# Boundary sums of V with 128 contraction rows, turned rows added last, two stores in place of four

### What does this kernel compute?

```python
x = x + _L0_conv_ref(_ln_c(x), w_qkv, b_qkv, w_proj, b_proj)
t = _to_tokens(x)
t = t + _L0_ffn_ref(_ln_t(t), router_w, w1, b1, w2, b2)
# in _L0_conv_ref
attn = softmax(einsum('bhnc,bhnlc->bhnl', q, k_w)) * mask_w
out = einsum('bhnl,bhnlc->bhnc', attn, v_w)
out = out @ w_proj.T + b_proj
# in _L0_ffn_ref, per expert e
h = gelu(tokens @ w1[e] + b1[e]); y = h @ w2[e] + b2[e]
out = out + combine[:, e:e + 1] * y
```

### Which lines change?

The sums contract over all 128 rows. The rows beyond the live ones are made zero in the selecting operand: a new table `alive` in the constants, and four operands `slots[j]` that POOL multiplies out at the end of the main loop, in a part of `qrot` that is free by then. The sum with j = 0 opens the accumulation; `turned_back(k)` closes it, behind the four sums, with a semaphore `nat_done` for which `attend` waits. The waits for the bank move from `turned_back` to the first sum. Each pair of stores to the two DRAM copies becomes one store whose source is read twice with a step of zero. `prb` is zeroed in full, 8 columns more.

```diff
+    t["alive"] = p[:, None] // 8 < NCC - np.arange(HC)[None]
...
+        slots = [v(qrot, L + j * C, (1, C)) for j in range(VGROUPS)]
...
             def turn_out(a, z, done):
-                for i in range(2):
-                    sp.dma_start(dv(frd, i * C * L + a * Q, (L, C), (1, (z - a) * Q)), frot[:, a * Q:z * Q]).then_inc(done, 16)
+                sp.dma_start(dv(frd, a * Q, (L, C), (C * L, 2), (1, (z - a) * Q)),
+                             v(wide, a * Q, (0, 2), (1, (z - a) * Q))).then_inc(done, 16)
...
-            gp.memset(kx, 0.0).then_inc(S["kx_zero"], 1)
+            gp.memset(prb[:], 0.0).then_inc(S["kx_zero"], 1)
...
                 if i == SZ - 1:
+                    for j in range(VGROUPS):
+                        gp.tensor_tensor(v(qrot, L + j * C, (TW, VGROUPS), (1, TW)),
+                                         cv("slot_of", (0, VGROUPS), (1, TW), off=24 - 8 * j),
+                                         cv("alive", (VGROUPS, VGROUPS), (0, TW), off=j), ALU.mult
+                                         ).then_inc(S["slots_ready"], 1)
...
             def turned_back(k):
-                if k < 2:
-                    pe.wait_ge(S["masked"], SZ)
-                    pe.wait_ge(S["o_used"], SZ)
-                else:
-                    pe.wait_ge(S["att_nat"], (1, 3)[k - 2])
                 pe.wait_ge(nat_in[k], 16 * len(TURNED[k]))
-                mm(bank(NATB[k], (1, Q)), cv("perm"), v(sbd, k * Q, (1, Q)), start=True, stop=False, skip_group_check=True)
+                mm(bank(NATB[k], (1, Q)), cv("perm"), v(sbd, k * Q, (1, Q)), start=False, stop=True, skip_group_check=True
+                   ).then_inc(S["nat_done"], 1)
...
+                pe.wait_ge(S["slots_ready"], VGROUPS)
+                if j == 0 and k < 2:
+                    pe.wait_ge(S["masked"], SZ)
+                    pe.wait_ge(S["o_used"], SZ)
+                elif j == 0:
+                    pe.wait_ge(S["att_nat"], (1, 3)[k - 2])
                 for m in range(members(j)):
-                    n8 = live(j + VGROUPS * m)
-                    src = v(slabs, late_buf(n) + m * Q, (1, Q), parts=n8) if late else v(pr[n & 1], m * Q, (1, Q), parts=n8)
-                    last = mm(bank(NATB[k], (1, Q), parts=TW, p0=TW * m), cv("slot_of", (1, TW), off=24 - 8 * j, parts=n8), src,
-                              start=False, stop=(j + VGROUPS * (m + 1) >= HC - 1 and j >= 2), skip_group_check=True)
+                    src = v(slabs, late_buf(n) + m * Q, (1, Q)) if late else v(pr[n & 1], m * Q, (1, Q))
+                    last = mm(bank(NATB[k], (1, Q), parts=TW, p0=TW * m), slots[j][:, TW * m:TW * (m + 1)], src,
+                              start=(j == 0), stop=False, skip_group_check=True)
...
             def attend(k):
-                dve.wait_ge(S["vused_late"], vlate(k, VGROUPS - 1) + 1)
+                dve.wait_ge(S["nat_done"], k + 1)
```

More of the change, by code:

```diff
@@ L285, in program @@
             kh_zero kh_copied eb_red av_done o_used fd_ready
-            late_mats rot_first rot_out eb_perm eb_out vprod vprod_late vused vused_late rden rexp_ready r_nat rn_out att_nat
+            late_mats slots_ready rot_first rot_out nat_done eb_perm eb_out vprod vprod_late vused vused_late rden rexp_ready r_nat rn_out att_nat
             xb_ready cen_ready cen_sq cen_out cen_var cen_std cen_rstd rstd_wide tokens logit_ready route second
@@ L538, in _ @@
             sp.wait_ge(S["inj_ready"], SZ)
-            sp.wait_ge(S["rot_first"], 32)
+            sp.wait_ge(S["rot_first"], 16)
             turn_in(0)
-            sp.wait_ge(S["rot_out"], 32)
+            sp.wait_ge(S["rot_out"], 16)
             for k in range(1, NQ):
@@ L1181, in _ @@
             rn_rows(1)
-            turned_back(0)
             vsum(0, 0)
             vsum(0, 1)
-            turned_back(1)
             vsum(0, 2)
             vsum(0, 3)
+            turned_back(0)
             x_part(0)
@@ L1198, in _ @@
             vsum(1, 3)
+            turned_back(1)
             pe.wait_ge(S["w_late"], 16 * 7)
@@ L1201, in _ @@
             up(0, 1)
-            turned_back(2)
             vsum(2, 0)
@@ L1228, in _ @@
             vsum(2, 3)
+            turned_back(2)
             step(0, 3)
             eb_rows(3)
-            turned_back(3)
             step(0, 4)
@@ L1237, in _ @@
             vsum(3, 3)
+            turned_back(3)
             step(0, 6)
```

### What does the profiler show before the change?

The page is one execution under the profiler, slowest core; times in us unless marked ns, Lnnn a source line. Parts: engine busy times, 40 slices in busy tenths (PEclk is TensorE's granted clock), DMA queues, the critical chain, the costliest instruction groups (busy, mean ns, idle before and its releaser), DMA issues.

```text
span 521.8 us, 16704 instructions
## 1 busy us (share of the span) xinstructions
PE 459.8 (88%) x7018; PEld 291.2 (56%) x7018; DVE 305.1 (58%) x763; ACT 275.8 (53%) x485; POOL 214.8 (41%) x263
## 2 busy tenths in 40 slices
PE   4999936599999999999999999669987994999697
PEld 2799914377766777776667776521322451255343
DVE  2330456399998999998888997422234238015233
ACT  2320248588898989999999786210101130034232
POOL 9303260567665655666667673570201005001000
PEclk9775558699999999999999999876856697579989
DMA  6089886456576657666565448770000000000520
GB/s 197 8 287 254 228 290 204 154 191 203 203 222 197 206 180 259 210 206 208 188 199 182 160 163 225 214 221 9 0 1 0 0 2 0 0 16 1 190 83 28
DMA packets 38760, 75.53 MB, mean 145 GB/s; under 512 B 9460, under 2 KB 25733, under 8 KB 37869
## 3 DMA queue, kind: packets, MB, share of 16 engines
q1 hardware_dynamic: 37822, 72.95, 44.4%
q0 software_dynamic: 144, 1.31, 0.7%
q10 hardware_dynamic: 720, 0.22, 0.2%
HBM read 44.08 MB, written 29.26 MB: 141 GB/s over the span
## 4 chain that ended last, share of the span: by engine, by line
PE 80%; issue 6%; DVE 5%; DMA 4%; POOL 2%; ACT 2%; SPq 0%; DVEq 0%; POOLq 0%; ACTq 0%
PE ps L966 19%; PE ps L1058 10%; PE ps L989 9%; PE ps L1011 7%; PE ps L971 6%; PE ps L1161 4%; PE ps L1116 4%; PE ps L931 3%; PE ps L992 3%; PE ps L924 3%; PE ps L997 2%; DVE prb L1429 1%; DMA slabs<-combd 1%; PE ps L887 1%; PE ps L1069 1%
## 5 line engine op out<-in xcount | busy, mean ns | idle before, releaser
L966 PE MATMUL ps<-slabs 128*32 128x401 f32 x528 | 118.9, 515 | 21.2 <-POOL slabs L596 18.6
L966 PE MATMUL ps<-prb,slabs 128*32 128x401 f32 x494 | 115.3, 519 | 0.0
L1355 DVE CUSTOM_DVE_ANT_0 scn<-ps,con 128x401 f32<-128x401 f32 x120 | 64.9, 571 | 31.9 <-PE ps L971 31.7
L770 ACT ACTIVATE exb<-scn,lowest 128x401 f32<-128x401 f32 x120 | 74.2, 621 | 10.6 <-DVE lowest L1355 10.4
L971 PEld LDWEIGHTS ps<-con,slabs 128*32 128x32 f32 x960 | 42.6, 112 | 48.9 <-issue 48.2
L1345 DVE COPY_PREDICATED slabs<-con,zt 128x1152 f32<-128x1152 int32 x41 | 66.7, 1626 | 0.1
L589 POOL TENSOR_TENSOR slabs<-con,qrot 128x192 f32<-128x192 f32 (+4 forms) x67 | 31.3, 471 | 81.4 <-DVE slabs L1345 76.8
L971 PE MATMUL ps<-con,slabs 128*32 128x128 f32 x960 | 62.2, 278 | 0.1
L759 ACT ACTIVATE prb<-slabs 64x1169 f32<-64x1169 f32 x40 | 47.2, 1180 | 13.6 <-DVE slabs L1345 13.0
L989 PE MATMUL ps<-con,exb 128*128 128x128 f32 x360 | 49.3, 281 | 1.0 <-issue 0.5
L1011 PE MATMUL ps<-pm,slabs 128*32 128x78 f32 (+19 forms) x2720 | 48.5, 221 | 0.2 <-DVE osel L1389 0.2
(11 more groups left out here) (161 smaller groups left out, 768.9 us busy)
## 6 DMA issues: line engine op xcount, KB each, us to landing
slabs<-zsl SPq DMA_DIRECT2D x40, 539.5 KB, 3.9
zsl<-uv SPq DMA_DIRECT2D x44, 484.5 KB, 3.6
slabs<-combd SPq DMA_DIRECT2D x2, 1600.0 KB, 8.5
ebs<-zsl SPq DMA_DIRECT2D x4, 539.5 KB, 7.6
slabs<-kimd SPq DMA_DIRECT2D x2, 881.7 KB, 12.0
vimd<-vimg SPq DMA_DIRECT2D x1, 1612.0 KB, 5.6
xt<-x_in SPq DMA_DIRECT2D x8, 200.0 KB, 6.9
kimd<-prb SPq DMA_DIRECT2D x1, 1596.0 KB
```

Source lines behind the costliest of these rows:

```text
L770: nc.scalar.activation(v(ex[x & 1], a, (1, NC3)), v(scn, (x & 1) * NB * NC3 + a, (1, NC3)), ACT.Exp, scale=-1.0, bias=lowest[:, NB * (x & ...
L966: mm(bank(g, (1, NC3), parts=TW, p0=TW * i), w, v((kt, kh)[b & 1][x & 1], b // 2 * C, (1, NC3)), start=first, stop=False, skip_group_check ...
L1355: nc.vector.tensor_tensor_reduce(v(scn, i * NC3, (1, NC3)), bank(g, (1, NC3)), cv("pos"), 1.0, 3e38, ALU.add, ALU.min, lowest[:, i:i + 1]) ...
```

### How fast was the old version?

| | |
|---|---|
| median of the runs | 521.24 us |
| the profiled execution's own time | 523.58 us |
| its span | 521.8 us |
| TensorE, ScalarE, VectorE, GpSimd busy | 459.8, 275.8, 305.1, 214.8 us |
| line 1058, records and mean | 80 (of `prb`), 675 ns |

### Did it help?

The edit saved 8.6% of the run time.

The changed kernel takes 474.86 us (median of four runs, 474.57 to 650.92) against 520.57 for the kernel before in the same measurement; the ratio is 0.914, 95% interval 0.908 to 0.919. Measured twice more beside the experiments it was 0.916 (0.907 to 0.925) and 0.918 (0.914 to 0.922). The forecast was 476. The run of 650.92 us had TensorE at a mean granted clock of 0.554, which no other run of the study did (the next lowest has 0.854), and the ratios leave out it and every run over 1.5% above the fastest of its kernel, while the medians take in all. It was the one profiled, so the rows of "after" come from a later profile of the same kernel, `whole_again`, of 477.17 us.

A forecast was written before the change was run, and what follows sets the result against it. The boundary sums of V (line 1058), in three steps and often at half clock, were taken to bound the second half; 33 + 4.5 + 9.5 = 47 us saved, 2 charged, from 523.6 gave 478.6, or 476 against the median; range 465 to 491.

The forecast's parts named there:

- quarters 0 and 1: From 343.7 us, walked through sums, products, routing and experts: sum (2,0) at 368.3 us, where before it began at 397.6.
- to product (3,0): From 413 to quarter 3's product at 430.6: three sums save 1.57 each, turned rows add 0.67; 4.5 us earlier.
- to quarter 1's experts: Stretch from 441.6 to 464.4: shorter sums and six matmuls of 0.67 end it at 454 to 455, 9.5 us earlier.
- charged for clock and hops: 2 us charged for half clock in quarters 0 and 1, where TensorE stands still, beside the waits for DVE.
- A sum costs what line 966 costs: Boundary sums of V with 128 rows four times: 0.80 us at the full clock, 1.5 at half.
- After sum (2,0): Sum (2,0) at 1.5 us plus the same 10.8 at half clock: 380 in place of 412.97, 33 us earlier altogether.
- 430.6 to 441.6 at nothing: Before sum (3,1): no gain, since DVE's routing lies beside POOL's 5.78 us of late products.
- The turned rows last: Start of quarter 0: sum (0,0) starts at once, without waiting for turned rows that land at 348.7; first wait 5.1 us.
- The clock stays low: Rival: clock low from 344 to 455 us because TensorE waits more often; 25 us more, 501 us; chance 0.10.
- The pairs: Rival: a sum's matmuls run in pairs only, 1.4 us at full clock, 2.75 at half; 486 us; chance 0.07.
- the slower case: Rival: no two matmuls side by side, a sum takes four steps, 2.67 and 5.3 us; 552 us; chance 0.03.
- The signs: Expected marks: idle TensorE before sums released by DVE's product, turned-row waits within 1 us, DVE routing held up to 2.8.

The follow-up runs named there:

- rows_64: Changed kernel with each sum contracting over its live rows or 64, whichever is more (120, 88, 64, 64): 492.3 us, ratio 0.946 to the kernel before.
- pool_buffers: Changed kernel with three buffers for POOL's late products in place of two: 476.69 us, ratio 0.918 to the kernel before.
- whole_change: The changed kernel run once more, unaltered, beside the first experiments: 476.36 us, ratio 0.916 to the kernel before.
- route_later: Changed kernel with DVE's second routing part of quarter 1 moved behind its weighting of the last expert: 467.47 us, ratio 0.899 to the kernel before.
- order_only: Changed kernel with sums over the live rows and four stores as before, keeping turned rows last and the moved waits: 507.1 us, 0.976 to before.
- stores_only: Kernel before with two stores for the turned rows in place of four, nothing else: 519.05 us, ratio 0.998.

### Why was the prediction right?

The sum by its own steps, the profile of the changed kernel beside them, us:

| step of the prediction | before | forecast | measured |
|---|---|---|---|
| up to the end of the reciprocal rows | 343.7 | 343.7 | 345.9 |
| quarters 0 and 1, to sum (2,0) | 54.0 | 24.6 | 26.9 |
| to the attention part of quarter 1 | 15.1 | 11.7 | 8.6 |
| to product (3,0) | 17.9 | 13.1 | 13.2 |
| to sum (3,1) | 11.0 | 11.0 | 11.0 |
| to quarter 1's experts | 22.7 | 13.2 | 11.5 |
| the rest | 57.5 | 57.5 | 58.4 |
| charged for clock and hops | | 2 | |
| span | 521.8 | 476.8 | 475.4 |

- **A sum costs what line 966 costs**: right, 0.81 and 1.56 us against 0.80 and 1.5. The reading behind it, three steps in one sum for three kinds of row counts, is what rows_64, rows_72 and the records' starts show.
- **Quarters 0 and 1**: the total was 2.3 us short, about the 2 that were charged, and the reason given for its last part was wrong. I had TensorE at the full clock up to the first expert and DVE held by POOL. In fact the sums of 359.80 and 363.40 and the turned rows (1.63) ran at half clock, ACT started its table load 3.6 us later than in the walk (counted from the reciprocal rows), and DVE's hold of 0.6 us vanished in the wait for ACT. pool_buffers shows that.
- **After sum (2,0)** I took half clock for nearly all of the way; in this profile it rose at about 377, and 8.6 us is what that leaves. In whole_change half clock came again until 386, and the leg was 12.2: the 11.7 of the forecast lies between the two. The sums at 410.72 and the six matmuls behind them had the full clock too, 1.7 us better than forecast. So one clock term too bright and two too dark came out even, which is luck and not the walk; the savings on the sums are not.
- **430.6 to 441.6 at nothing**: right, 11.0 both times, and route_later shows the cause that was named.
- **The turned rows last** were given a wait of 5.1 us. With the old sums the order brings 12 to 13: the clock had also fallen in the wait for the sums right behind it. In the whole change only 5 us of it remain beside the rows (481.1 against 476.4). I take it that short sums lose less to the clock; no run separates this.
- **The clock stays low** (rival at 501): wrong, 0.903 over the span against 0.859. TensorE's busy time fell by 50 us and it waits 3.6 us more, but from 377 to 393 it has 1.00. The rule of the Trainium skill (TensorE: Matmul & The Clock Gate, Part 1 and the closing table) that idle gaps lower the clock agrees with whole_again, where it fell in the waits of 4.8 us ahead of 372.76 and 8.2 us ahead of 405.53. That sustained work raises it does not hold for the old sums: they kept TensorE busy at 0.50 for 13 and 18 us, and in order_only the clock fell in the midst of them.
- **The pairs** (486) are rows_64's case and not the change's; **the slower case** would have needed sums over 2.37 us. Neither occurred. (The slower case was also priced low: four steps at 2.67 us leave out the 0.12 that each of the three steps was given.)
- **The signs**: TensorE's idle time ahead of the sums ends with DVE's products, and it waits 0.46 us for the turned rows, under the 1 us allowed. DVE's step in quarter 0's routing was held to 0.76 us in place of the 2.4 taken from before.
- **Head and end** are 2.2 and 0.9 us longer than in the one profile of before. The head's part is 2.0 us of main loop, which the section on the stores leaves open.

### What carries over to other kernels?

Matmuls in different column quarters ran side by side here only where their row counts fell into one class (over 64, 33 to 64, up to 32); pad short contractions with zeros in the small, stationary operand rather than letting 120, 88, 56 and 24 rows follow one another. Look at how long a group of such matmuls takes from start to start, not at a record's duration, which is the same in both cases. When such a group shrinks, walk the other engines' order through the gap it leaves: here the next limit was a DVE routing that stood beside POOL's products, and moving one call was worth 8.6 us more.

### What did the runs show of the hardware?

- Contraction over 72 rows is as quick as over 128 in this pattern, and over 64 rows, mixed with more, half as quick: 0.81 and 1.59 us for four matmuls of 400 columns.
- TensorE was at 1.2 GHz while busy without a gap for 13 and 18 us with the old sums, and for over 25 of 26 us in stores_only (350 to 376). In the changed kernel the sums of quarter 0 and the first two of quarter 1 ran at 2.4 GHz. In place of the 18 us the changed kernel is at 1.2 GHz too, but only until 410.9: there a wait of 8.2 us stands ahead.
- A DVE step with both inputs in SBUF waits until POOL's instruction is done: 32 columns took 2.68 us beside a late product and 0.19 without, and ended at 400.43, 0.05 us behind that product. DVE's own product, which reads PSUM and SBUF, kept its 1.82 beside POOL's (394.55). The Trainium skill (SBUF — State Buffer, Who interferes with whom) has this for DVE instructions with two SBUF inputs, and puts `tensor_scalar` among those that can contend by another way; the trace has 0.93 us for one at 401.45 beside POOL, and 0.17 for two others (369.92, 402.41) with POOL idle.
- A wait can cost more than its length: order_only, which removed one of 5 us, was 12 to 13 us quicker up to the attention part of quarter 1.
